# Pairwise field interaction: loading x in groups of four slabs in place of two

## The edit

A load of x brings four slabs in place of two, so a tile has four loads of 1 MB whose rows are 8 KB, in place of eight of 512 KB with rows of 4 KB. A load of the next tile is issued when the last step that reads any of its four slabs is done. The host lays x out to match. In the first tile, loads of x and of W alternate from the first on.

```diff
-LOAD_SLABS = 2
+LOAD_SLABS = 4
 LOADS = SLABS // LOAD_SLABS
...
-            load_x(0, 0)
-            load_x(0, 1)
-            load_w(0)
-            for g in range(2, LOADS):
+            for g in range(LOADS):
                 load_x(0, g)
-                if g % 2:
-                    load_w(g // 2)
-            for c in range(LOADS // 2, W_LOADS):
+                load_w(g)
+            for c in range(LOADS, W_LOADS):
                 load_w(c)
```

## The computation

```python
# x: (4096, 32, 64), W: (496, 64, 64)
xi = x[:, IDX_I, :]
xj = x[:, IDX_J, :]
out = jnp.einsum('bpd,ped->bpe', xi, W) * xj      # (4096, 496, 64)
```

## Baseline

| | |
|---|---|
| time, median of 3 runs | 1329.71 us (1329.48 to 1329.73) |
| the profiled execution | 1329.43 us, span 1327.6 us |
| TensorE matmuls busy | 1166.0 us (88%) |
| VectorE busy | 1178.0 us (89%) |
| DMA | 562.41 MB, mean 424 GB/s |
| chain that ended last | VectorE 58%, DMA 31%, issue 9% |
| stores | 124 of 4096 KB, median 27.7 us from issue to landing |
| loads of x | 64 of 512 KB, median 15.6 us |
| loads of W | 8 of 992 KB, median 21.7 us |

### Its profile

How to read it: one execution, slowest core, us unless ns; L and a number is a source line. 1 busy time by engine, 2 the same in 40 slices (tenths; PEclk the granted TensorE clock), 3 DMA queues, 4 the chain that set the end, 5 groups by cost and what they waited for, 6 DMA issues and landing times.

```text
span 1327.6 us, 9742 instructions
## 1 busy us (share of the span) xinstructions
PE 1166.0 (88%) x4096; PEld 323.9 (24%) x4096; DVE 1178.0 (89%) x1088; POOL 0.2 (0%) x4
## 2 busy tenths in 40 slices
PE   7999869999699996999869998699986999879991
PEld 2222222222222222222222222222222222222220
DVE  6999869999599996999869998699987999779992
POOL 0000000000000000000000000000000000000000
PEclk9999979999799997999969999799997999989996
DMA  9999999999999999999999999999999999999996
GB/s 392 425 437 427 431 436 427 434 426 431 437 429 432 432 431 429 432 430 428 431 421 413 430 435 431 409 412 435 433 425 408 418 431 427 437 412 426 439 426 297
DMA packets 28268, 562.41 MB, mean 424 GB/s; under 512 B 3136, under 2 KB 3136, under 8 KB 12352
## 3 DMA queue, kind: packets, MB, share of 16 engines
q1 hardware_dynamic: 17856, 520.10, 91.2%
q10 hardware_dynamic: 10368, 41.69, 7.8%
HBM read 41.68 MB, written 520.09 MB: 423 GB/s over the span
## 4 chain that ended last, share of the span: by engine, by line
DVE 58%; DMA 31%; issue 9%; PE 1%; ACTq 0%; DVEq 0%
DVE store_ring L195 53%; DMA out_laid<-store_ring 19%; DMA x_t<-in_x 12%; DVE store_ring L191 5%; PE products L224 1%; DMA w_t<-in_w 0%; ACTq L159 0%; DVEq L120 0%
## 5 line engine op out<-in xcount | busy, mean ns | idle before, releaser
L224 PE MATMUL products<-x_t,w_t 64*128 64x512 f32 x4096 | 1166.0, 654 | 134.0 <-DVE store_ring L195 106.7
L195 DVE TENSOR_TENSOR store_ring<-products,x_t 128x1024 f32<-128x1024 f32 x960 | 1092.8, 1212 | 124.1 <-DMA x_t<-in_x 50.0
L224 PEld LDWEIGHTS products<-x_t,w_t 64*128 64x128 f32 x4096 | 323.9, 190 | 975.3 <-DVE store_ring L195 872.2
L191 DVE TENSOR_TENSOR store_ring<-products,x_t 64x512 f32<-64x512 f32 x128 | 87.7, 685 | 1.9
L248 POOL MEMSET const-bfloat16-1.0<- 128x1 bf16 x1 | 0.1, 101 | 0.0
L248 POOL MEMSET const-uint8-127<- 128x1 uint8 x1 | 0.1, 101 | 0.0
L248 POOL MEMSET const-float32-0.0<- 128x1 f32 x1 | 0.1, 98 | 0.2 <-issue 0.2
L248 POOL MEMSET const-float32-1.0<- 128x1 f32 x1 | 0.1, 98 | 0.0
## 6 DMA issues: line engine op xcount, KB each, us to landing
out_laid<-store_ring SPq DMA_DIRECT2D x124, 4096.0 KB, 27.7
x_t<-in_x ACTq DMA_DIRECT2D x64, 512.0 KB, 15.6
w_t<-in_w ACTq DMA_DIRECT2D x8, 992.0 KB, 21.7
```

The costliest lines, as they stand in the source:

```text
L191: last = nc.vector.tensor_tensor(store_ring[half(h), at:at + COLS], products[half(h), slot, h * COLS:(h + 1) * COLS], x_t[half(h), m, :], ...
L195: last = nc.vector.tensor_tensor(store_ring[:, at:at + 2 * COLS].rearrange("p (q b) -> p q b", q=2), products[:, slot, :].rearrange("p (q ...
L224: last = nc.tensor.matmul(products[:, slot, banks[h] * COLS:(banks[h] + 1) * COLS], w_t[half(h), at:at + P], x_t[half(h), sender // 2, :], ...
```

## Timing with the edit

The edit hardly moved the run time (-0.14%).

The kernel with four-slab loads takes 1327.92 us (median of 20 runs, 1327.70 to 1328.10), the kernel before 1329.63 us over the same runs: 1.71 us less, a ratio of 0.9986 (0.9980 to 0.9993). The profiled span went from 1327.6 to 1326.2 us.

What follows compares the result with a forecast made beforehand. The prediction took the DMA transfers to bound the kernel, with a lagging engine setting the end: 1329.7 us less 2.9 for packets saved and 0.5 for idle share gives 1326.3 us, range 1321.5 to 1329.9.

Steps and rivals of the forecast that it cites:

- The transfers bound the kernel, and a lagging engine sets the end: Whole kernel: store packets fill 91.2% of 16 engines' span, loads 7.8%; after 1316 us one lagging DMA engine sets the end.
- VectorE's pauses at a tile's start shrink, and that brings almost nothing: Tile starts: of 12 us of VectorE's pause some 3 remain, but almost none lies on the path setting the end.
- Each load packet alternates with a store packet, so larger rows load faster per byte: Loads at a tile's start: each packet alternates with a 1.2 us store packet; 8 KB packets bring 1 MB in 12 us, not 22.
- A packet costs 10 ns beyond its bytes, 2.9 us in all: Load queue: 10 ns per packet beyond its bytes; 4,096 row and 512 small packets fewer save 46 us over 16 engines, 2.9 us.
- Another 0.5 us from the idle share near 1000 us: Stretch near 1000 us: a little of the DMA engines' idle share may come back, 0.5 us.
- The opening brings nothing: Kernel's opening: the same bytes are sent in almost the same order, so no gain.
- The way to slower, queues that share by bytes and pauses that grow until the last engine runs dry: Seven boundaries: 1 MB takes 22 us, pauses grow 3 us each, lagging engine partly runs dry: 1334 us; slower 0.06.

## Review

### Why the direction was right and the size twice too large

The main cause: the end is set by one DMA engine that lags behind the other fifteen and has work nearly all the time, and joining two 4 KB rows of x into one of 8 KB takes some 5 to 7 ns off that engine's work for each packet saved. It saves 256 packets on each engine. Putting just those packets back, with the store rows cut in two in both kernels so that pauses stay short, cost 1.38 us; the change gave 1.71 us. (VectorE's waits for x rose from 0.3 to 43.0 us with it, but longer ones, 72.9 us in all, cost nothing where the last load of each tile was held back.) The packet records, sorted into engines by start and end, agree: on the last engine the rows of x took 81.5 us before and 80.0 and 79.6 us in two traces of the changed kernel, and its store packets 1221.6 us in all three. The remaining 0.3 us was not isolated. The 32 small packets per engine at the ends of transfers that fell away are worth 0.2 us of it by the records, where the next packet starts some 6 ns after one of them.

- *The transfers bound the kernel, and a lagging engine sets the end*: right. From 1316 us to the end of the changed kernel the DMA share is 0.06 and then 0.03, one engine of 16. The share of 0.14 from 1316 to 1322 us before the change was not two engines, as it was read, but nearly all of them until 1317 us and one from 1318.7 us on. After the change most engines finish about 6 us sooner and the lagging one 1.4 us, and the time followed the lagging one.
- *VectorE's pauses at a tile's start shrink, and that brings almost nothing*: right. VectorE's waits for x fell from 87.4 to 41.8 us, and three quarters of that came back as waits for store slots. With the last load of each tile held back by five steps they rose to 72.9 us, and the kernel took 1327.82 us, against 1328.00 for the changed kernel on the same chip. The pause left at the first boundary was forecast at 3 us and is 5.74.
- *Each load packet alternates with a store packet, so larger rows load faster per byte*: right. With 1 MB loads, 16 rows of 4 KB per engine put two landings 21.4 us apart; in the kernel before, two loads of eight such rows landed 11.0 us apart. The Trainium skill (DMA: Bandwidth & Descriptors, section "Queues, rings and completion order") has an engine go round its queues packet by packet, with typically 9 to 17 descriptors (orders to move one run of bytes) in a packet. The turns agree, but not that size: these landings fit one row in a turn, and in the records of the kernel before, sorted into engines, most load rows stand alone between two store rows.
- *A packet costs 10 ns beyond its bytes, 2.9 us in all*: this is the term that failed by size. It came from the sum of the packets' durations, and those overlap by 3 to 4 ns from one packet to the next on an engine. By the distance between starts, two 4 KB packets take 310.8 ns and one of 8 KB 305.9, so the price is 4.9 ns, that is 256 x 4.9 = 1.25 us, and 1.38 us was measured; with the small packets it is some 1.4 us in place of 2.9. On the slow engine itself the rows of x came to 1.5 us less after the change, some 6 ns a packet. How near 1.25 and 1.38 lie is in part luck: in the run that put the packets back, the rows took 1.8 us more there and the stores 0.8 us less.
- *Another 0.5 us from the idle share near 1000 us*: wrong. The dip did fill (DMA share 0.91 to 0.99), but it was idle time of engines that do not end last: in the sorted records of the kernel before, the last engine has no gap there, and 0.2 us of idle time after the opening.
- *The opening brings nothing*: not tried by itself. The bytes go out in the same order, and the first transfers land as before: TensorE's first wait for weights is 8.0 us in both traces.
- *The way to slower, queues that share by bytes and pauses that grow until the last engine runs dry*: it did not happen. The pauses shrank, which sharing by bytes would not give, but long pauses do cost time. With the load rows cut to 4 KB and the loads left at 1 MB, pauses of 7.5 and 16.8 us at the first boundary let the DMA share fall to 0.79, and the kernel took 1371.09 us. So up to some 12 us of pause at a boundary cost nothing here and some 24 us cost a lot.

### What to carry to other kernels

Where stores saturate the DMA engines, look at the tail of the span: a DMA share of about one engine in sixteen (0.06 here) shows one engine at work alone. If it has had work all along, as here, only what lightens that engine counts, not the mean share and not another engine's pauses, as long as the pauses stay short. Price packets by the distance between their starts, not by their durations. When two queues share the engines packet by packet, as here, the smaller queue's row size sets how fast it loads (1 MB in rows of 4 KB took 21.4 us): keep its rows long where a load is waited for at a boundary.

### What was not expected of the hardware

One DMA engine lags steadily. Followed back from the last packet in the second trace of the changed kernel, its 32 KB packets take mostly 1226 to 1255 ns from 1208 to 1307 us, while the others work, and 1213 ns in the last 14 us, when it works alone. Sorted into engines, all its store packets together take some 22 us beyond 1213 ns each in the kernel before, the others' 4 to 6 us. The records name no engine, and chains can stray where packets of two engines end together, so this is a reading and not a proof; what slows that engine was not tried. The Trainium skill (DMA: Bandwidth & Descriptors, section "Latency and other measured facts") has engines 7 and 15 as usually slower than the rest in traces and ties that, as a best guess, to transfers issued from GpSimd. This kernel issues none from there, and no run here tells which of the sixteen its slow engine is.

Cutting every store row in two, 15,872 packets more, cost only 2.0 us, less than half of the 4.7 us that the distance between starts gives. By the sorted records, what the slow engine's stores took beyond the others' usual length per packet fell with it from some 22 us to 20, which makes up most of the gap; why it fell stays open.
